# Edge attributes handed over as columns and receivers as rows, loaded tile pair by tile pair

## The diff under test

The host now hands over two arrays in another layout: `edge_attr_t`, 64 x 98 x 128, in which the attributes of a tile lie as columns, and `dst_t`, 98 x 128, in which the receivers of a tile lie as a row. SyncE loads them for two tiles at a time behind the store of the split block: the attributes into 64 partitions (1 KB each), the receiver rows spread over all 128 partitions (1 KB each), into rings of four tiles. What goes: the loads of all attributes ahead of the stage, VectorE's copy of a tile of attributes, TensorE's transpose of it, ScalarE's copy of the transpose, and the two matmuls that spread the receivers. VectorE's comparison reads the loaded rows (int32, SBUF) in place of PSUM.

```diff
         decay = la(4)
         acc = la(C + 4)
 
-        attr = la(NT, RBF)
         ends = la(2, NT, dt=I32)
         dst_f = la(NT)
         dst_p = la(NT)
         dst_c = la(NT)
-        dst_hl = la(2, NT, dt=BF16)
         ei = la(3, NT, dt=I32)
         cut = la(NT)
         cut2 = la(NT)
...
         slot_c = la(4, dt=I32)
         goal = la(4, dt=I32)
         emb = la(4, C)
-        attr_c = la(2, P)
-        attr_t = la(2, P)
+        attr_t = la(4, P)
+        dst_across = la(4, P, dt=I32)
         equal = la(2, P)
         junk_p = la(P)
         lead = la(2, 4)
...
         kinds_in = [sem(f"kinds_in{k}") for k in range(4)]
         slots_in = [sem(f"slots_in{k}") for k in range(4)]
         emb_in = [sem(f"emb_in{k}") for k in range(4)]
-        edge_cols = sem("edge_cols")
-        attr_tr = sem("attr_tr")
-        attr_t_ready = sem("attr_t_ready")
-        dst_row = sem("dst_row")
+        pair_in = [sem(f"pair_in{k}") for k in range(2)]
         filter_ready = sem("filter_ready")
         equal_ready = sem("equal_ready")
         lead_step = sem("lead_step")
...
         LOOP_B = (8, 8 + (NB - 4 - 8) // 4 * 4)
         LAST_B = NB + 5
         LOOP_C = (4, 4 + (NC - 3 - 4) // 4 * 4)
-        N_WEIGHTS = 18
+        N_WEIGHTS = 15
 
         block = ctx.enter_context(nc.Block())
 
...
             load(b1_c[:], a["L0_ffn_b1"].rearrange("(m p) -> p m", p=P), spread=True)
             load(mem_k[:], a["L0_mix_mem_kv"][0].rearrange("h d m -> (h d) m"))
             load(mem_v[:], a["L0_mix_mem_kv"][1].rearrange("h d m -> (h d) m"))
-            part112 = FULL_LANES // 16 * 16
-            sp.wait_ge(pool_init, 4)
-            load(attr[0:part112], a["edge_attr_64"][0:part112 * NT, :].rearrange("(p t) c -> p t c", t=NT))
-            load(attr[part112:FULL_LANES], a["edge_attr_64"][part112 * NT:n_full, :].rearrange("(p t) c -> p t c", t=NT))
-            load(attr[FULL_LANES:FULL_LANES + 1, 0:LAST_LANE], a["edge_attr_64"][n_full:E, :].rearrange("(p t) c -> p t c", p=1))
-
             def load_a(s):
                 if s.within(NB):
                     wait(sp, normed, (s - 3).n)
...
                 if b.within(NB):
                     wait(sp, xlo_ready, b.n + 1)
                     sp.dma_start(split_block(b), xs_a[:, b.ring(4)].rearrange("p h k f -> p (h k f)")).then_inc(xs_stored[b.ring(4)], 16)
+                t = s - 2
+                if t.ring(2) == 0 and t.within(NT):
+                    k = t.ring(4)
+                    wait(sp, filter_ready, (t - 2).n)
+                    wait(sp, equal_ready, (t - 2).n)
+                    sp.dma_start(attr_t[0:RBF, k:k + 2], a["edge_attr_t"][:, bass.ds(t.n, 2), :]).then_inc(pair_in[k // 2], 16)
+                    sp.dma_start(dst_across[:, k:k + 2], a["dst_t"][bass.ds(t.n, 2), :].unsqueeze(0).to_broadcast([P, 2, P])).then_inc(pair_in[k // 2], 16)
 
             run_steps(sp, 0, NB + 3, *LOOP_A, load_a)
 
...
                 if q.ring(2) == 0 and q.within(NB):
                     wait(act, log_ready, q.of(1, 2) + 1)
                     sc.activation(seed_a[:, k], log_a[:, k], ACT.Exp, scale=-0.5).then_inc(seed_ready, 1)
-                t = s
-                if t.within(NT):
-                    wait(act, attr_tr, t.n + 1)
-                    wait(act, filter_ready, (t - 1).n)
-                    sc.copy(attr_t[0:RBF, t.ring(2)], psum[5][0:RBF, 0:P]).then_inc(attr_t_ready, 1)
                 if s.within(NB):
 
                     n = rows_of(s)
...
             chain(v.tensor_scalar(cut2, cut2, CUTOFF, -float(np.pi) / CUTOFF, ALU.min, ALU.mult))
             v.tensor_scalar(cut2, cut2, float(np.pi) / 2, None, ALU.add).then_inc(angle_ready, 1)
             v.tensor_copy(dst_f, ends[:, 0])
-            v.tensor_copy(ident_b[:], ident[:])
-            v.tensor_scalar(ei[:, 0], ends[:, 0], 0xFF00, None, ALU.bitwise_and)
-            chain(v.tensor_scalar(ei[:, 1], ends[:, 0], 0xFF, None, ALU.bitwise_and))
-            v.tensor_copy(dst_hl[:, 0], ei[:, 0])
-            chain(v.tensor_copy(dst_hl[:, 1], ei[:, 1]))
             dve.wait_ge(counted, 1)
             chain(v.tensor_scalar(touched, psum[7][:, 0:COLS], 0.5, None, ALU.is_gt))
             ranks(touched, rank, rk, 1)
...
                     wait(dve, stats_step, at + 1)
                     v.tensor_tensor(pq[:, 0:2].rearrange("p f e -> p e f"), bn[:, :, 1:3], bn[:, :, 4:6], ALU.add)
                     v.tensor_tensor(pq[:, 2], bn[:, :, 1], bn[:, :, 4], ALU.subtract).then_inc(stats_step, 1)
-                t = s + 1
-                if t.within(NT):
-
-                    wait(dve, attr_tr, (t - 1).n)
-                    v.tensor_copy(attr_c[:, t.ring(2), 0:RBF], attr[:, bass.ds(t.n, 1), :]).then_inc(edge_cols, 1)
                 if stats:
                     wait(dve, stats_step, at + 2)
                     v.scalar_tensor_tensor(pq[:, 3], pq[:, 2], 0.25, pq[:, 2], ALU.mult, ALU.mult).then_inc(stats_step, 1)
...
                 edges = t.within(NT)
                 if edges:
 
-                    wait(dve, dst_row, t.n + 1)
+                    wait(dve, pair_in[k4 // 2], t.of(32, 4) + 32)
                     wait(dve, merged, (t - 1).n)
-                    v.tensor_scalar(equal[:, k], psum[7][:, 0:P], dst_f[:, bass.ds(t.n, 1)], None, ALU.is_equal).then_inc(equal_ready, 1)
+                    v.tensor_scalar(equal[:, k], dst_across[:, k4], dst_f[:, bass.ds(t.n, 1)], None, ALU.is_equal).then_inc(equal_ready, 1)
                 if stats:
                     wait(dve, stats_step, at + 5)
                     v.scalar_tensor_tensor(pow_in[:, kq, 1], pow_in[:, kq, 0], RMS_FLOOR ** 2 / C, pq[:, 4], ALU.mult, ALU.max).then_inc(pow_in_ready, 1)
...
                     ins.then_inc(xt_ready, 1)
                 t = s
                 if t.within(NT):
-                    k = t.ring(2)
-                    wait(pe, edge_cols, t.n + 1)
+                    k = t.ring(4)
+                    wait(pe, pair_in[k // 2], t.of(32, 4) + 32)
                     wait(pe, msg_ready, t.n)
-                    t_.transpose(psum[5][:, 0:P], attr_c[:, k], ident[:]).then_inc(attr_tr, 1)
-                    mm(psum[7][:, 0:P], dst_hl[:, 0, bass.ds(t.n, 1)].to_broadcast([P, P]), ident_b[:], True, False)
-                    mm(psum[7][:, 0:P], dst_hl[:, 1, bass.ds(t.n, 1)].to_broadcast([P, P]), ident_b[:], False, True).then_inc(dst_row, 1)
-                if t.within(NT):
-                    wait(pe, attr_t_ready, t.n + 1)
                     mm(psum[5][:, 0:C], attr_t[0:RBF + 1, k], wd_f[:], True, True).then_inc(filter_ready, 1)
                 t = s - 1
                 if t.within(NT):
...
 
     nc = bacc.Bacc("TRN2", target_bir_lowering=False, num_devices=1)
     arrays, args = {}, {}
-    for name in NAMES:
-        v = np.ascontiguousarray(inputs[name])
+    edges = inputs["dst"].shape[0]
+    tiles = -(-edges // P)
+    attr_lanes = np.zeros((P * tiles, inputs["edge_attr_64"].shape[1]), np.float32)
+    attr_lanes[:edges] = inputs["edge_attr_64"]
+    dst_lanes = np.full((P * tiles,), inputs["x"].shape[0], np.int32)
+    dst_lanes[:edges] = inputs["dst"]
+    laid = dict(inputs, edge_attr_t=attr_lanes.reshape(P, tiles, -1).transpose(2, 1, 0), dst_t=dst_lanes.reshape(P, tiles).T)
+    for name in NAMES + ["edge_attr_t", "dst_t"]:
+        v = np.ascontiguousarray(laid[name])
         arrays[f"in_{name}"] = v
         args[name] = nc.dram_tensor(f"in_{name}", v.shape, mybir.dt.from_np(v.dtype), kind="ExternalInput").ap()
     out = nc.dram_tensor("layer_out", inputs["x"].shape, F32, kind="ExternalOutput").ap()
```

More of the change, by code:

```diff
@@ L90, in graph_layer @@
     E = a["src"].shape[0]
-    RBF = a["edge_attr_64"].shape[1]
+    RBF = a["edge_attr_t"].shape[0]
     HID = a["L0_mix_w_out"].shape[0]
@@ L123, in graph_layer @@
         ident = sb("ident", [P, P])
-        ident_b = sb("ident_b", [P, P], BF16)
         ones = sb("ones", [P, P])
@@ L603, in _ @@
                             compare_op=ALU.is_ge, fill=0.0, base=DH - 1, pattern=[[DH, HEADS], [0, DH]], channel_multiplier=-1).then_inc(constants_ready, 1)
-            g.memset(attr, 0.0).then_inc(pool_init, 1)
             pool.wait_ge(weights_in, 16 * N_WEIGHTS)
@@ L965, in _ @@
             v.memset(small[:], 0.0)
-            v.memset(attr_t, 1.0)
-            v.memset(attr_c, 0.0)
+            v.memset(attr_t[RBF:RBF + 1], 1.0)
             v.memset(bn, 0.0)
@@ L1678, in _ @@
             run_steps(pe, 0, NC, *LOOP_C, step_c)
-NAMES = ["x", "src", "dst", "edge_attr_64", "edge_weight", "node_type_100", "L0_gnn_embed_table", "L0_gnn_W_dist", "L0_gnn_b_dist", "L0_gnn_W_comb",
+NAMES = ["x", "src", "dst", "edge_weight", "node_type_100", "L0_gnn_embed_table", "L0_gnn_W_dist", "L0_gnn_b_dist", "L0_gnn_W_comb",
          "L0_gnn_b_comb", "L0_mix_w_qkv", "L0_mix_mem_kv", "L0_mix_w_out", "L0_mix_b_out", "L0_mix_g_out", "L0_mix_g_pre", "L0_ffn_wr", "L0_ffn_br",
```

## The program it belongs to

```python
W = (edge_feats @ W_dist + b_dist) * cut[:, None]        # edge_feats 12500 x 64, W_dist 64 x 256
x_j = embed_table[node_z][senders]
msgs = x_j * W
agg = jax.ops.segment_sum(msgs, receivers, num_segments=node_feats.shape[0])
out = jnp.concatenate([node_feats, agg], axis=1) @ W_comb + b_comb
...
xn = _layernorm(x)
x = x + gnn(..., xn, src, dst, edge_weight, edge_attr_64, ...) + mix(xn, ...)    # mix: linear attention over all nodes
x = x + ffn(_layernorm(x))                                                       # FFN on the K best rows by a router score
```

## Where the time went without the edit

| | |
|---|---|
| time, median of 3 runs | 2824.76 us (2820.85 to 2833.18) |
| time of the profiled execution | 2833.3 us, its span 2831.3 us |
| mean granted TensorE clock | 0.952 of full speed |
| busy share of the span | PE 91%, DVE 79%, POOL 64%, ACT 55% |
| 140 to 700 us (first stage): of each 70 us | PE 67 us busy, DVE 60 to 61, ACT 54, POOL 48; clock 1.00; DMA share 0.65 to 0.68 |
| 0 to 70 us | DMA share 0.91, 287 GB/s; clock 0.72 |
| a load of x, 512 KB, issue to landing | 5.0 us (median of the whole run) |
| a store of a split block, 512 KB | 3.3 us |

### Its profile

One profiled execution on the slowest core, in us unless ns is written; L12 is line 12 of the kernel. 1 busy time (PEld: TensorE's weight loads), 2 busy tenths in 40 slices (PEclk: granted clock), 3 DMA queues, 4 the chain that ended last, 5 costly groups with the idle time before them and its releaser, 6 DMA issues.

```text
span 2831.3 us, 71977 instructions
## 1 busy us (share of the span) xinstructions
PE 2563.6 (91%) x18109; PEld 1938.0 (68%) x18109; DVE 2224.6 (79%) x7581; ACT 1544.4 (55%) x4197; POOL 1818.7 (64%) x1496
## 2 busy tenths in 40 slices
PE   5599999999989999999999813899999999999997
PEld 1477777777768888888888612566666666666665
DVE  8488888888769999999999876666676676766763
ACT  0477777777738888888888810332332332322321
POOL 1366666666678888888888512456656656656562
PEclk7699999999999999999999955999999999999999
DMA  9866666666589999999999602233223223223231
GB/s 287 104 186 192 196 187 191 189 194 186 162 192 258 249 256 252 255 254 255 254 252 257 183 20 35 58 70 80 73 71 80 75 71 79 76 71 78 74 77 41
DMA packets 322340, 433.14 MB, mean 153 GB/s; under 512 B 165517, under 2 KB 243662, under 8 KB 322142
## 3 DMA queue, kind: packets, MB, share of 16 engines
q1 hardware_dynamic: 190270, 290.12, 34.2%
q0 software_dynamic: 106624, 128.86, 23.4%
q10 hardware_dynamic: 25376, 13.31, 2.4%
HBM read 251.42 MB, written 155.23 MB: 144 GB/s over the span
## 4 chain that ended last, share of the span: by engine, by line
PE 60%; DVE 14%; issue 10%; POOL 5%; DMA 5%; ACT 4%; DVEq 1%; POOLq 0%; ACTq 0%; SPq 0%
PE bank L1470 55%; POOL area L661 5%; PE bank L1528 3%; DVE area L1227 2%; ACT area L848 2%; DMA area<-area 2%; PE bank L1512 1%; DVE area L1206 1%; DMA slot_tab<-area 1%; DVE area L1216 1%; DVE area L1317 1%; ACT area L752 1%; DVE area L1194 1%; DVE area L1291 1%; DMA layer_out<-area 1%
## 5 line engine op out<-in xcount | busy, mean ns | idle before, releaser
L661 POOL DMA_INDIRECT area<-agg_tab,idx_b x392 | 617.7, 1576 | 111.6 <-issue 105.2
L873 ACT ACTIVATE area<-bank,b_c 128x512 f32<-128x512 f32 x392 | 269.4, 687 | 723.8 <-PE bank L1470 723.8
L1470 PE MATMUL bank<-area,w_s 128*128 128x512 bf16 x2352 | 520.5, 382 | 40.6 <-DMA area<-area 38.8
L1470 PE MATMUL bank<-w_s,area 128*128 128x256 bf16 x4704 | 521.4, 273 | 0.0
L1470 PEld LDWEIGHTS bank<-w_s,area 128*128 128x128 bf16 x4704 | 460.2, 98 | 63.6
L692 POOL DMA_INDIRECT area<-layer_out,area x196 | 206.7, 1054 | 395.1 <-issue 226.4
L1470 PEld LDWEIGHTS bank<-area,w_s 128*128 128x128 bf16 x2352 | 227.8, 98 | 322.3 <-issue 44.8
L1470 PE MATMUL bank<-area 128*128 128x257 f32 (+5 forms) x1693 | 288.3, 343 | 45.3 <-DVE area L1388 20.8
L1470 PE MATMUL bank<-wc_s,area 128*128 128x256 bf16 (+1 forms) x2352 | 277.2, 275 | 12.6 <-DVE area L1206 12.6
L1470 PEld LDWEIGHTS bank<-area 128*128 128x128 f32 (+4 forms) x1693 | 218.3, 168 | 99.3 <-DVE area L987 34.5
L1418 DVE TENSOR_TENSOR area<-area 128x512 bf16<-128x512 f32 x392 | 271.4, 692 | 13.5
(11 more groups left out here) (299 smaller groups left out, 4997.7 us busy)
## 6 DMA issues: line engine op xcount, KB each, us to landing
area<-in_x SPq DMA_DIRECT2D x194, 512.0 KB, 5.0
xs_tab<-area SPq DMA_DIRECT2D x98, 512.0 KB, 3.3
area<-xs_tab SPq DMA_DIRECT2D x98, 512.0 KB, 7.2
layer_out<-area SPq DMA_DIRECT2D x97, 512.0 KB
agg_tab<-area ACTq DMA_DIRECT2D x1, 12800.0 KB, 62.8
area<-agg_tab,idx_b POOLq DMA_INDIRECT x392, 6.8
area<-layer_out,area POOLq DMA_INDIRECT x196
area<-row_tab,area POOLq DMA_INDIRECT x196
```

Of the source, the lines that this page charges most:

```text
L661: g.indirect_dma_start(x_r[:, k, j], None, agg_tab, bass.IndirectOffsetOnAxis(ap=idx_b[:, k, j:j + 1], axis=0), bounds_check=TABLE - 1, co ...
L873: sc.activation(h_f[:, m % 4], psum[2 + m % 4][:], ACT.Gelu_apprx_tanh, bias=b1_c[:, m:m + 1]).then_inc(h_act, 1)
L1470: return t_.matmul(o, lhs, rhs, start=first, stop=last)
```

## Timing with the edit

The edit hardly moved the run time (+0.47%).

| | before | after |
|---|---|---|
| time, median of 14 runs each | 2824.08 us (2820.85 to 2833.18) | 2837.98 us (2833.29 to 2843.86) |
| ratio, 95% interval | | 1.0047 [1.0038, 1.0056] |
| span of the profiled execution | 2831.3 us | 2840.7 us |
| first add of a tile to the table (GpSimd) | 116.25 us | 112.83 us |
| last add | 781.68 us | 792.79 us |

The kernel is 0.5% slower, not faster. The first stage starts 3.4 us earlier, takes 14.6 us more, and the second begins 11.5 us later (789.58 and 801.12 us). The stages behind it take about the same. The times of a stage come from one profiled execution of each kernel: 2833.3 us for the kernel before and 2842.6 us for the one after, 9 and 5 us above their medians, so a difference between two of them is good to some us only.

What follows compares the result with a forecast made beforehand. The prediction took TensorE to set the first stage's pace, at 6.81 us a step. From 2824.8 us it took 45 off, gave 15 back and took 6 off for the start: 2789 us, range 2772 to 2806.

Steps and rivals of the forecast that it cites:

- TensorE sets the pace, and 0.46 us a step come off it: First stage: TensorE busy 67 us of each 70; removing transpose and ScalarE's copy saves 0.46 us a step, 45 us over 98.
- The give-back of 15 us through VectorE and GpSimd: First stage: the slot-gather chain holds TensorE 0.9 us per four steps in place of 0.3, taking back 0.15 a step.
- They should not be waited for: New pair loads, 192 KB per two tiles: issued about 9 us before TensorE needs them, so no wait expected.
- The way to the other side: Pairs land 12 us after issue, behind the store; TensorE waits 3 us each, 147 us, about 2930 us; slower: chance 0.03.
- The start: 6 us counted: Before the first stage: without 3.1 MB of attributes the table's fill ends sooner, ahead of the slot_tab store; 6 us saved.

## Review

### Why the forecast of a faster kernel was wrong

**The main cause.** The pair loads put 192 KB for every two tiles on the DMA engines that also carry GpSimd's small gathers and adds. With them the slot gather lands in a median of 3.5 us in place of 2.4, and GpSimd, which stood for the landing of its last add nowhere from 200 to 760 us, does so in 37 steps. GpSimd runs these transfers in an order where the add of a tile waits for the landing of the add before, with the slot gather of a later tile behind it. Every fourth step VectorE refills the buffer of indices that the gathers read and waits until the last of them has landed, 1.9 us each in place of 0.64, and TensorE and ScalarE then wait for VectorE. With the pair loads cut to 1 KB each, and every issue and wait left in place, the kernel took 0.990 of the time of before; with them whole, 1.0047. The difference is 1.5%, 41 us, some of it from a start that was 6.6 us earlier. With the loads made for the first four tiles only, the kernel took 39 us less than the changed one. The same loads added to the kernel before, where nobody read them, cost 20 us.

**TensorE sets the pace, and 0.46 us a step come off it: right.** The transpose and ScalarE's copy left the chain. A step in the chain of waits took 6.81 us, all of it TensorE and the copy; TensorE's own pieces after it sum to 6.25 us, so 0.56 went, more than was counted: beside the 0.46, the piece of 18 matmuls behind the copy is 0.27 us shorter (3.48 for 3.75), and that of the keys 0.17 longer (1.46 for 1.29). The gain is real: with the gathers ahead of the add on GpSimd in both kernels, the change makes the kernel 1.0% faster, about 29 us.

**The give-back of 15 us through VectorE and GpSimd: the mechanism right, the size wrong.** The prediction saw the wait for the slot gather every fourth step and the chain behind it. It put 0.9 us on TensorE in four steps in place of 0.3; the trace after shows four steps of 27.9 us against 25.0 us of TensorE's own work, so 2.9 us. The sum carried over the landing times of before as if they were constants. With the traffic gone, a step took 6.60 to 6.62 us, 1.4 to 1.5 us in four steps over TensorE's own; so a part of the miss, some 5 to 7 us, is there without the traffic. The forecast of 30 us off 98 steps of 6.86 meant 6.55. With the traffic it was 7.01.

**"They should not be waited for": true, and taken for more than it says.** This is the step that failed. The loads were judged by whether their own readers would wait, and so they stand in the sum at nothing; the runs that take them away put them at 39 to 41 us. Their own readers indeed did not wait: they land in 4 to 5 us, TensorE uses them 7 to 8 us after their issue (issued at 430.40 and 431.00, used at 438.42; the prediction had 9 us), and no wait for them shows in the trace. What they delay is the transfers of others. The DMA share in the stage rose from about 0.66 to 0.72. The Trainium skill says on the page "DMA: Bandwidth & Descriptors", section "Queues, rings and completion order", that each DMA engine takes turns between the queues it has work for. The trace agrees in so far as SyncE's loads and GpSimd's gathers are in different queues (q1 with 90.6 MB and q0 with 20.8 MB, 200 to 760 us) and the slot gathers still land later: 3.4 to 4.1 us in steps behind a pair and about 2.4 us in the others. That the turns are what delays them, no run shows.

**The way to the other side: the wrong one was named.** The prediction let the kernel be slower if the pairs themselves landed after 12 us and TensorE waited 3 us for each (with 49 pairs that gives 2936 us, not the 2930 that it says). They never did. The slower kernel came by way of GpSimd's gathers, which the prediction had in its hands as the chain that it said the change did not touch.

**How much of it is GpSimd's order.** With the adds split over two tables, of which one is not read, so that none waits for the last, the changed kernel took 2826.75 us, 11 us less: the wait for the adds is a part. With the two gathers moved ahead of the add, and all the traffic kept, it took 2790.6 us, 47 us less. The slot gather still took 3.1 us to land there, but VectorE's waits for it from 200 to 760 us summed to 0.4 us in place of 36.2. So the late landing costs most where the gather stands behind two waits in the order of one engine. How much it costs in the better order is not measured; at 6.47 us a step over TensorE's own 6.25 it can't be more than 21 us.

**The start: 6 us counted, 3.4 came, and for another reason.** Without the 3.1 MB of attributes the fill of the table landed in 45.6 us in place of 62.8. But the store of the slots, on which the chain stands, was not shorter for it (37.4 us, before 35.75, where it differs by up to 4 us between profiles of kernels with the same start). What moved is its issue, by 4.6 us. Under 1 us of these are the instructions of VectorE that prepared the receivers. The rest was there before them: VectorE is through with its counting at 51.9 us in place of 55.6. GpSimd's clearing of the tile of all attributes, which the change also took away, ran from 4.1 to 9.4 us, and VectorE's first instruction on the receivers took 3.57 us beside it, up to its end; the same instruction takes 0.21 us after. It took 3.56 to 3.61 us in all three profiled kernels that clear the tile and 0.21 us in all five that don't. So 3.4 of the 4.6 us go with the clearing, a term that the prediction did not have. Why VectorE is slow beside it, no run shows.

What stays open: which of the two loads of a pair, 128 KB of receivers or 64 KB of attributes, does more of the harm, and whether it is their bytes or their 192 packets. No run parts them.

### What to carry to other kernels

A load that nobody waits for can still be paid by small transfers in flight beside it: list whose landings the critical loop runs through, and give them slack before adding bytes. Look at the order on the engine that issues gathers: a gather that feeds a later step goes ahead of an operation that waits for a landing. Look also at what a wait for a gather is for: here it was to refill the gather's index buffer, and a longer buffer, which no run tried, might move that wait too. The order of the gathers was worth 5 us before the change and 47 us after it, and it decided whether the change won or lost.

### What the runs showed of the hardware

- With 192 KB more for every two steps, at a mean DMA share of only 0.72 (0.66 before), the median slot gather of 128 rows lands 1.1 us later (3.5 us for 2.4) and the embedding gather 1.2 us later (5.3 for 4.1). The node type's gather, issued just ahead of them, stays at 2.6 us.
- The store of 196 KB to the slot table takes 31 to 37 us over the eight kernels profiled, about 5 GB/s at 37 us, in packets of 16 bytes (11,780 in 35 us), with the DMA engines nearly fully busy. Taking away the 3.1 MB that moved on the same engines just before made no difference that rises above that spread. The Trainium skill's page "DMA: Bandwidth & Descriptors", section "Specifications", says that transfers under 512 B miss the line rate; this store agrees.
- An instruction of VectorE on 128 x 98 int32 that takes 0.21 us alone took 3.57 us while GpSimd cleared a tile of 128 x 6272 (5.32 us), and ended when that ended (9.5 and 9.4 us).

The queue of that store in the kernel after, 62 to 97 us (packets, MB, share of 16 engines):

```profile
q10 hardware_dynamic: 11780, 0.19, 106.0%
```
